# Two 16-wide attentions: the order of score products, whole-array items and their readers

**Profile.** One profiled execution on the slowest core, in us unless ns is written; L12 is line 12 of the kernel. 1 busy time (PEld: TensorE's weight loads), 2 busy tenths in 40 slices (PEclk: granted clock), 3 DMA queues, 4 the chain that ended last, 5 costly groups with the idle time before them and its releaser, 6 DMA issues. The chain is left out here.

```text
span 1614.0 us, 29915 instructions
## 1 busy us (share of the span) xinstructions
PE 1433.7 (89%) x9965; PEld 1163.6 (72%) x9965; DVE 1081.3 (67%) x2503; ACT 843.3 (52%) x1968; POOL 469.2 (29%) x415
## 2 busy tenths in 40 slices
PE   4899888999999969999999997899957799888886
PEld 4566557888888857888888874799945697655553
DVE  4677755666666658777787777644467865587877
ACT  2465652444444448666676775255544453555441
POOL 2111112667777530000000001355422421133340
PEclk8899999999999979999999999999978999899987
DMA  5322134555555476554554444122173010221110
GB/s 146 127 84 87 62 102 174 128 158 148 140 133 137 88 165 145 131 120 111 131 134 106 100 142 139 35 75 79 63 241 115 12 40 22 83 84 62 63 48 27
DMA packets 140114, 168.98 MB, mean 105 GB/s; under 512 B 20136, under 2 KB 131880, under 8 KB 137448
## 3 DMA queue, kind: packets, MB, share of 16 engines
q1 hardware_dynamic: 115032, 131.43, 28.3%
q0 software_dynamic: 16032, 27.01, 7.9%
q10 hardware_dynamic: 8944, 9.17, 1.9%
HBM read 75.66 MB, written 24.12 MB: 62 GB/s over the span
## 5 line engine op out<-in xcount | busy, mean ns | idle before, releaser
L1099 DVE TENSOR_REDUCE a_nmax<-a_s 128x2 f32<-128x512 f32 x256 | 170.7, 685 | 95.8 <-PE a_s L1014 95.1
L1317 ACT ACTIVATE a_probT<-a_t 128x512 f32<-128x512 f32 x256 | 151.5, 601 | 158.5 <-PE a_t L1018 129.8
L522 DVE TENSOR_REDUCE a_nmax<-a2f_bank 128x2 f32<-128x512 f32 x128 | 88.0, 688 | 73.5 <-PE a2f_bank L411 73.5
L629 ACT ACTIVATE a_prob<-a2f_bank,a_nmax 128x256 f32<-128x256 f32 x256 | 120.0, 479 | 33.0 <-DVE a_nmax L522 32.9
L1905 POOL DMA_INDIRECT x_rows<-early_hn,scatter_row x60 | 130.1, 2169 | 16.4 <-issue 16.4
L1606 PE MATMUL a2f_bank<-f_rowsT_hi,area_odd_parts 128*128 128x512 f32 x384 | 132.4, 395 | 1.7 <-DVE f_rowsT_lo L1730 1.7
L70 POOL TENSOR_TENSOR a_rstd<-a_veps,minus_half 128x2 f32<-128x2 f32 x24 | 17.2, 716 | 400.7 <-DVE a_veps L64 400.6
L1838 ACT ACTIVATE f_gate<-a2f_bank 128x512 f32<-128x512 f32 x64 | 38.3, 599 | 126.5 <-PE a2f_bank L1606 97.7
L1742 DVE TENSOR_TENSOR f_y<-f_gate,a2f_bank 128x512 f32<-128x512 f32 x64 | 44.1, 688 | 77.9 <-ACT f_gate L1838 44.9
L638 ACT COPY a_probT<-a2f_bank 128x512 f32<-128x512 f32 x128 | 75.9, 594 | 22.0 <-PE a2f_bank L419 20.7
L529 DVE TENSOR_SCALAR a_prob<-a_prob,a_rinv 128x256 f32<-128x256 f32 x256 | 83.3, 368 | 4.6
(11 more groups left out here) (437 smaller groups left out, 4556.4 us busy)
## 6 DMA issues: line engine op xcount, KB each, us to landing
area_odd<-in_L_experts SPq DMA_DIRECT2D x15, 1536.0 KB
a_k_hi<-a_k_fresh_hi SPq DMA_DIRECT2D x128, 128.0 KB, 2.4
area_odd_parts<-area_even_parts SPq DMA_DIRECT2D x192, 64.0 KB, 2.6
a_k_lo<-a_k_fresh_lo SPq DMA_DIRECT2D x64, 128.0 KB, 2.4
a_q<-a_q_fresh_lo SPq DMA_DIRECT2D x64, 128.0 KB, 2.4
a_q<-a_q_fresh_hi SPq DMA_DIRECT2D x62, 128.0 KB, 2.4
a_ctxT<-in_ctxT SPq DMA_DIRECT2D x32, 128.0 KB, 2.8
a_ka<-a_k_hi SPq DMA_DIRECT2D x64, 64.0 KB, 2.6
```

The costliest lines, as they stand in the source:

```text
L522: nc.vector.tensor_reduce(nmax[:, u % NPROB, :], ps_score[u % NB][:, :, :], AX.X, ALU.max, negate=True).then_inc(sem["nmax"], 1)
L629: last = nc.scalar.activation(prob[:, u % NPROB, i, :], ps_score[u % NB][:, i, :], ACT.Exp, bias=nmax[:, u % NPROB, i:i + 1], accum_out=rs ...
L1099: nc.vector.tensor_reduce(nmax[:, u % 2, :, i * PPU + j], ps_s[i][:, :, :], AX.X, ALU.max, negate=True).then_inc(sem["nmax"], 1)
L1317: nc.scalar.activation(probT[:, t % NPT, i, :, :], ps_t[i][:, :, :], ACT.Exp).then_inc(sem["exp"], 1)
```

**Old kernel.**

- time, median of 3 runs (lowest to highest): 1616.38 us (1608.74 to 1617.85)
- span of the profiled execution: 1614.0 us
- the profiled execution's own time: 1614.0 us, by its span
- TensorE matmul busy: 1433.7 us, 89%
- VectorE busy: 1081.3 us, 67%
- ScalarE busy: 843.3 us, 52%
- scores of layer 0 (line 1014): 26.7 to 202.5 us
- scores of layer 6 (line 1014): 1358.0 to 1562.1 us

**Task.**

```python
def _L0_xattn_ref(q, k, v, Wq, bq, Wk, bk, Wv, bv, Wo, bo):
    qh = (q @ Wq.T + bq).reshape(B, Nq, H, D).transpose(0, 2, 1, 3)      # H = 16, D = 16
    kh = (k @ Wk.T + bk).reshape(B, Nkv, H, D).transpose(0, 2, 1, 3)
    vh = (v @ Wv.T + bv).reshape(B, Nkv, H, D).transpose(0, 2, 1, 3)
    attn = jax.nn.softmax(jnp.einsum('bhqd,bhkd->bhqk', qh, kh) * D ** -0.5, axis=-1)
    out = jnp.einsum('bhqk,bhkd->bhqd', attn, vh).transpose(0, 2, 1, 3).reshape(B, Nq, C)
    return out @ Wo.T + bo
...
x = x + _L0_xattn_ref(_layernorm(x), ctx_1024, ctx_1024, ...)
...
x = x + _L3_xattn_ref(_layernorm(x), ctx_1024, ctx_1024, ...)           # layer 6, the same form
x = x + _L3_ffn_ref(_layernorm(x), L3_ffn_weight, L3_ffn_bias)          # layer 7
```

**Patch.** TensorE issues both calls of a step one behind the other and the items after them. VectorE reads the items of the step before ahead of both maxima, where it read them between the two. ScalarE copies the product with the values ahead of both exponentials, where it did so between them; its DMA issues for the maxima (`place_maxima`) stay between the two exponentials and behind the second.

```diff
@@ TensorE
             for T in range(FIRST, LAST):
                 t = T - LAG
                 scores_and_shifted(T, t, 0)
+                scores_and_shifted(T, t, 1)
                 for this in rounds_at(T):
                     project(*this)
-                scores_and_shifted(T, t, 1)
                 if group_at(T) is not None:
                     weighted_values(group_at(T))
@@ VectorE
             for T in range(FIRST, LAST + 1):
-                if 0 <= T < NT:
-                    largest(T, 0)
                 for this in rounds_at(T - 1):
                     read_round(*this)
                 if 0 <= T < NT:
+                    largest(T, 0)
                     largest(T, 1)
@@ ScalarE
+                if group_at(T - 1) is not None:
+                    keep_output(group_at(T - 1))
                 if 0 <= t < NT:
                     exponentials(t, 1)
                 for kind, n in rounds_at(T - 1):
                     if kind == "mT":
                         place_maxima(n, 0)
-                if group_at(T - 1) is not None:
-                    keep_output(group_at(T - 1))
                 if 0 <= t < NT:
                     exponentials(t, 0)
```

**After the run.** Faster: a run takes 1.5% less time than it did.

The kernel after the change took 1592.93 us (median of 4 runs, 1585.22 to 1598.02) against 1616.31 us before (1608.74 to 1617.85): ratio 0.9846, interval 0.9815 to 0.9877.

The account below looks back on a forecast made before the run. TensorE was taken to set the pace in layer 0, TensorE and VectorE together in layer 6. 1616.4 - 12.8 (fewer changes) + 6 (exposed issues) = about 1609 us, range 1594 to 1628 with 8 chances in 10.

Parts of the forecast that it names:

- Fewer changes of the array: TensorE, both attentions: one merge of row-tiled blocks per two steps, 64 in all at 0.20 us, saves 12.8 us.
- The exposed DMA issues and the readers' waits: ScalarE's 1.19 us of issues between the exponentials delay the second; about 0.2 us exposed, 32 times, adds 6 us.
- VectorE waits less for scores in layer 6: VectorE in layer 6: its 34.8 us of waits for scores should shrink; no gain was sized.
- The reads of items hold up both maxima: VectorE's reads of items now delay both maxima and wait for ScalarE's reading first; no separate size given.
- The loss that was feared, 1635 us,: ScalarE's issues exposed nearly whole, 32 x 1.0 = 32 us against 12.8 saved; slower by over 0.5% had chance 0.22.

Follow-up runs that it names:

- the control: The kernel after the change with one extra 128 x 128 whole-array transposition per step ahead of the first call: 1591.46 us, ratio 0.9829.

**Why the prediction was wrong.**

The forecast was 1609 us, 1594 to 1628, a gain of 7; measured were 1592.93 us, a gain of 23.4. The prediction took off 12.8 us for fewer changes of TensorE's array and put on 6 us for waits. The first term had about the right size; the second had the wrong sign, and the shorter waits of TensorE, about as large as the first term, were missing from the sum.

**The main cause.** TensorE issues the two calls of a step (the row-tiled products of the two heads) back to back and the whole-array items behind them. With TensorE's order alone changed, the kernel took 1595.89 us against 1618.75 for the old kernel beside it, most of the gain; what the readers' order adds lies within the intervals. The new order does two things, each worth about half. It takes 58 row-tiled blocks out of the two attentions, an estimate of 12 to 13 us. And TensorE waits less, which leaves 10 to 11 us of the 23.4; in the profiled executions its idle time in the two attentions fell by 15.8 us of the 27.3 that they lost. One reason for the shorter waits is that ScalarE comes to the items sooner: it read the transposed maxima 0.9 us after TensorE began to transpose them, 2.4 before, and issued the low part of the maxima's correction 3.3 us after that start, 4.3 before. With as few blocks, but the second head still behind the items and the product with the values as well, it was 2.4 us again, and the kernel took 1623.55 us against 1618.75: no gain. How much of the gain each single wait carries was not taken apart.

**Fewer changes of the array, 0.20 us each for 64 merges, 12.8 us: right in kind and about in size.** There are 58 merges, not 64, since not every product with the values had calls on both sides and an item ahead of them. In the settled batch rows, the third to the seventh of the eight, with four merges each, the work without waits fell by 0.9 us in layer 0 and by 0.9 to 1.0 in layer 6: 0.22 us a merge, an estimate of 13 us. A second way gives 12: one 128 x 128 transposition put between the two calls of each step cost 24.9 us more than the same one ahead of both (1616.38 against 1591.46 us), and made 117 blocks more, 0.21 us each. That it brought the time back to that of the old kernel is chance, as it adds twice as many blocks as the change took out. The page "TensorEngine Tiling (Array Packing)" of the Trainium skill (Key Properties) says that changing the tiling mode drains TensorE; the trace agrees, with 0.31 us into row-tiled work and 0.32 us back where two calls in a row have 0.115 us.

**The exposed DMA issues and the readers' waits, plus 6 us: this step failed, and its sign was wrong.** The prediction held that ScalarE's two issues, 1.19 us between the exponentials, would now hold back the second one and with it TensorE. They had held it back in the old order too: in 30 of 32 cases there, as after the change, the second exponential stood right behind the issues, about 0.8 us each after all else that it needs was done (24.2 us in all before, 23.7 after). And this does not reach the kernel's time: with the issues moved behind both exponentials it took 1591.29 us. Instead the waits of TensorE fell: its idle time in the two attentions went from 56.9 to 41.0 us. The wait for the correction's DMA fell by 8.7 us, that of the maxima's transposition by 7.8, that for exponentials by 5.3, against 7.7 more for maxima ahead of the calls. The prediction looked at what stands between the two exponentials and not at what they wait for: before, the second one of a step with an item stood behind this item on TensorE, and everything that ScalarE does after it, the reading of items and the issue of the correction, came late. In the step with the projection of the keys the issue of this low part moved from 0.29 us behind the projection's start to 1.33 us ahead of it.

**VectorE waits less for scores in layer 6: right, but not the lever.** Its waits for scores there fell from 43.4 to 13.4 us, of which ScalarE's readings took about 18 back. With TensorE's order alone they were still 33.9 us, with most of the gain there. With half of every maximum left out the new order was ahead of the old by 32.0 us, no less than the 23.4 with full maxima, so the length of VectorE's maxima did not make the gain. In layer 6 it limits the new order: with half maxima the stretch from its first to its last score product fell from 189.3 to 172.3 us.

**The reads of items hold up both maxima: seen, and small.** VectorE now waits for ScalarE's reading of items, some 40 us in the two attentions where it was 2. But TensorE's calls waited 27.1 us for maxima with the reads moved and 25.9 with the reads where they were (19.4 before), and the difference between these two kernels, 1592.93 and 1595.89 us, lies within the intervals.

**The loss that was feared, 1635 us,** from issues exposed nearly whole, did not come. The readers' order without TensorE's cost as much, 1638.61 us, but by another way: TensorE's calls waited 51.1 us for maxima where it was 19.4, and its granted clock was lower.

**What to carry to other kernels.**

Before sizing a reordering, ask which instruction stands behind which on the engine that reads it: moving work ahead on one engine brings forward everything that waits in program order behind its reader, DMA issues included. Saved engine time is worth its sum only if the next wait also comes sooner; here the same number of saved changes came with a gain of 23 us in one order, about half of it shorter waits, and with none in another. A dummy item put in two places of the same order prices a change in place, net of what the waits swallow; the row-tiled blocks have to be counted in both kernels, as here the control added some too.

**What the hardware showed that was not expected.**

- From the last weights of the values' product, which loads 32 columns of weights at a time, to the next row-tiled load took 0.52 us, more than the 0.31 from a full item. It is not a price of row-tiled work: with a whole-array transposition put there, the step from the values' product to it took 0.52 us too.
- 128 extra transpositions of 128 x 128 cost nothing measurable where TensorE would have waited for a maximum anyway (1591.46 against 1592.93 us).
- With the readers' order alone TensorE waited more, and its granted clock was 0.85 in layer 0 and 0.89 in layer 6, against 0.93 in both before, so a part of that loss is clock and not wait. The wait by itself shows in three settled rows of layer 0 with a granted clock of 1.00 in both kernels: 23.5, 23.8 and 23.5 us, 22.1 each before.
